# Expert tiles of at most 64 rows in two column groups, and no empty slots in the scatter-adds

### Which function is being tuned?

```python
shared = silu(x @ shared_wg.T) * (x @ shared_wu.T) @ shared_wd.T
scores = sigmoid(x @ gate_w.T)
topw, topi = top_k(scores, K); topw = topw / topw.sum(-1, keepdims=True)
...
buf = zeros((E, C, h)).at[e_flat, pos].set(xin, mode='drop')      # rows of each expert
g = silu(einsum('ech,eih->eci', buf, expert_wg))
u = einsum('ech,eih->eci', buf, expert_wu)
out_buf = einsum('eci,ehi->ech', g * u, expert_wd)
rows = out_buf[e_flat, pos]
routed = (rows.reshape(T, K, h) * topw[..., None]).sum(1)
return shared + routed
```

### What does the change do?

A tile of at most 64 rows takes another path. Its x is copied once, in float32, into 64 columns (xtf). Gate and up are then plain float32 matmuls of 64 columns of x against 256 columns of the weights, straight from the loaded buffer: half of the results goes to PSUM partitions 0 to 63, the other half to 64 to 127, in two column groups of TensorE. Down is done in the same way, 256 of the 512 output columns in each column group, so that a result row lies on two partitions, one half on each. Its scatter-add sends half rows of 1 KB, 128 of them, by a second table of row numbers (2n and 2n + 1) and weights. Every scatter-add, of a large tile too, now has a bounds check that leaves out the unused slots. The buffer of gate and up weights is released when gate and up of its item are done, and no longer when its low part is made. The weights are still split for every item. The items' table carries the kind of each tile (1 for large, 2 for small), and PE, DVE and POOL branch on it.

```diff
+HALF = P // 2
+TABLE = NR * E
...
+        self.xtf = [sb(f"xtf{i}_", [P, DC, HALF]) for i in range(2)]
...
-        guh, gul = ([sb(f"gu{n}{i}", [P, DC, 2 * I], F32R) for i in range(2)] for n in "hl")
+        guh = [sb(f"guh{i}", [P, DC, 2 * I], F32R) for i in range(2)]
...
-        tg = sb("slots_in", [P, NR, E, 2])
-        src, dst = sb("src_rows", [P, NR, E], I32), sb("dst_rows", [P, NR, E], I32)
+        tg = sb("slots_in", [P, 2, NR, E, 2])
+        src, dst = sb("src_rows", [P, NR, E], I32), sb("dst_rows", [P, 2, NR, E], I32)
+        upper = sb("upper", [P, 1])
...
+        gul = [sb(f"gul{i}", [P, DC, 2 * I], F32R) for i in range(2)]
...
+        half_rows = [a.rearrange("t (h n) -> (t h) n", h=2) for a in sums]
...
-                return nc.s_assert_within(self.more + half * E, 0, NR * E - 1, skip_runtime_bounds_check_because="only used where the item is valid")
+                return nc.s_assert_within(self.more if half else self.valid - 1, 0, 2 * TABLE - 1, skip_runtime_bounds_check_because="only used where the item is valid")
+
+            def kind(self, half):
+                return self.two if half else self.valid
...
-                sp.dma_start(tg[:, r, :, :], d.table.rearrange("(r p) e w -> p r e w", p=P)[:, r, :, :]).then_inc(s_slots[j], 16)
+                sp.dma_start(tg[:, 0, r, :, :], d.table.rearrange("(r p) e w -> p r e w", p=P)[:, r, :, :]).then_inc(s_slots[j], 16)
+            for j in range(2):
+                sp.dma_start(tg[j * HALF:(j + 1) * HALF, 1, :, :, :], d.table.rearrange("(r p) e w -> p r e w", p=P)[0:HALF, :, :, :]).then_inc(s_twice, 16)
...
-                        w_done(sp, "gu_low", its[k])
-                        sp.sem_inc(tick, 1)
+                        before(sp, "gu", its[k + 1])
                         load_gu(k % NW, es[k - part + 1])
...
-                nc.gpsimd.indirect_dma_start(sums[item.par], bass.IndirectOffsetOnAxis(ia[item.q][:, tile.half:tile.half + 1], 0), tile.ys[item.q][:, :], None,
-                                             compute_op=ALU.add).then_inc(s_added[item.par], 16)
+                rows = bass.IndirectOffsetOnAxis(ia[item.q][:, tile.half:tile.half + 1], 0)
+                with pool.If(item.kind(tile.half) < 2):
+                    nc.gpsimd.indirect_dma_start(sums[item.par], rows, tile.ys[item.q][:, :], None,
+                                                 bounds_check=T - 1, oob_is_err=False, compute_op=ALU.add).then_inc(s_added[item.par], 16)
+                with pool.Else():
+                    nc.gpsimd.indirect_dma_start(half_rows[item.par], rows, tile.ys[item.q][:, 0:D // 2], None,
+                                                 bounds_check=2 * T - 1, oob_is_err=False, compute_op=ALU.add).then_inc(s_added[item.par], 16)
...
-                                     scale=tg[:, :, :, :].rearrange("p r e w -> p (r e) w")[:, bass.ds(item.col(tile.half), 1), 1]).then_inc(tile.s["y_ready"], 1)
+                                     scale=tg[:, :, :, :, :].rearrange("p v r e w -> p (v r e) w")[:, bass.ds(item.col(tile.half), 1), 1]).then_inc(tile.s["y_ready"], 1)
...
+            act.wait_ge(s_twice, 32)
...
-                V.tensor_tensor(tile.xtl[item.par][:, :, :], xt_ps[tile.half][:, :].rearrange("p (c n) -> p c n", c=DC),
-                                tile.xth[item.par][:, :, :].bitcast(F32), ALU.subtract).then_inc(tile.s["xT_low"], 1)
-
-            def columns(table, item):
-                first = nc.s_assert_within(item.more, 0, (NR - 1) * E - 1, skip_runtime_bounds_check_because="only used where the item is valid")
-                return table[:, :, :].rearrange("p r e -> p (r e)")[:, bass.ds(first, 2, E)]
+                turned = xt_ps[tile.half][:, :].rearrange("p (c n) -> p c n", c=DC)
+                dve.sem_inc(tick, 1)
+                with dve.If(item.kind(tile.half) < (2 if tile.half else TABLE + 1)):
+                    V.tensor_tensor(tile.xtl[item.par][:, :, :], turned, tile.xth[item.par][:, :, :].bitcast(F32), ALU.subtract).then_inc(tile.s["xT_low"], 1)
+                with dve.Else():
+                    V.tensor_copy(tile.xtf[item.par][:, :, :], turned[:, :, 0:HALF]).then_inc(tile.s["xT_low"], 1)
...
             def gather_rows(item):
 
-                V.tensor_copy(ig[item.q][:, :], columns(src, item)).then_inc(s_ig, 1)
+                first = nc.s_assert_within((item.more & (TABLE - 1)) - E, 0, (NR - 1) * E - 1, skip_runtime_bounds_check_because="only used where the item is valid")
+                V.tensor_copy(ig[item.q][:, :], src[:, :, :].rearrange("p r e -> p (r e)")[:, bass.ds(first, 2, E)]).then_inc(s_ig, 1)
 
             def scatter_rows(item):
 
                 dve.wait_ge(s_go, item.i + (BIAS + 3))
                 dve.sem_inc(tick, 1)
-                V.tensor_copy(ia[item.q][:, :], columns(dst, item)).then_inc(s_ia, 1)
+                for half in range(2):
+                    ins = V.tensor_copy(ia[item.q][:, half:half + 1], dst[:, :, :, :].rearrange("p v r e -> p (v r e)")[:, bass.ds(item.col(half), 1)])
+                ins.then_inc(s_ia, 1)
...
+            V.tensor_scalar(two, left, float(P), None, ALU.is_gt)
+            V.tensor_scalar(kind0, left, float(HALF), None, ALU.is_le)
+            dve.drain()
+            V.scalar_tensor_tensor(kind1, left, float(P + HALF), two, ALU.is_le, ALU.mult)
+            V.scalar_tensor_tensor(col0, kind0, float(TABLE), at, ALU.mult, ALU.add)
+            dve.drain()
+            V.scalar_tensor_tensor(col1, kind1, float(TABLE), at, ALU.mult, ALU.add)
+            V.scalar_tensor_tensor(col0, col0, 1.0, valid, ALU.add, ALU.mult)
+            V.scalar_tensor_tensor(kind0, kind0, 1.0, valid, ALU.add, ALU.mult)
+            dve.drain()
+            V.tensor_scalar(col1, col1, float(E), None, ALU.add)
+            V.tensor_tensor(kind1, kind1, two, ALU.add)
...
+            dve.wait_ge(s_twice, 32)
+            V.tensor_scalar(tg[:, 1, :, :, 0], tg[:, 1, :, :, 0], 2.0, upper[:, 0:1], ALU.mult, ALU.add)
+            dve.drain()
+            V.tensor_copy(dst[:, 1, :, :], tg[:, 1, :, :, 0])
...
+            dve.wait_ge(d.s_kept, 16 * (SHA - KEEP))
             low_gu(0, 0, 0)
...
-                for c in range(DC):
-                    last = split_mm(gu_ps[tile.half][:, :], tile.xth[item.par], tile.xtl[item.par], guh[item.par], gul[item.par], c, DC)
-                last.then_inc(tile.s["gu"], 1)
+                with pe.If(item.kind(tile.half) < 2):
+                    for c in range(DC):
+                        last = split_mm(gu_ps[tile.half][:, :], tile.xth[item.par], tile.xtl[item.par], guh[item.par], gul[item.par], c, DC)
+                    last.then_inc(tile.s["gu"], 1)
+                with pe.Else():
+                    for c in range(DC):
+                        for a in range(2):
+                            out = gu_ps[tile.half][a * HALF:(a + 1) * HALF, :].rearrange("p (g n) -> p g n", g=2)[:, :, 0:P]
+                            w = wgu[item.w][:, c, :].rearrange("p (g a n) -> p g a n", g=2, a=2)[:, :, a, :]
+                            last = mm(out, tile.xtf[item.par][:, c, :], w, start=c == 0, stop=c == DC - 1)
+                    last.then_inc(tile.s["gu"], 1)
 
             def down(item, tile):
                 pe.wait_ge(s_wd[item.w], (item.wturn + 1) * 16)
                 done(pe, tile, "y_ready", item, 1)
                 done(pe, tile, "hT_copied", item)
-                for c in range(IC):
-                    last = mm(y_ps[tile.half][:, :], tile.ht[:, c, :], wd[item.w][:, c, :], start=c == 0, stop=c == IC - 1)
-                last.then_inc(tile.s["down"], 1)
+                with pe.If(item.kind(tile.half) < 2):
+                    for c in range(IC):
+                        last = mm(y_ps[tile.half][:, :], tile.ht[:, c, :], wd[item.w][:, c, :], start=c == 0, stop=c == IC - 1)
+                    last.then_inc(tile.s["down"], 1)
+                with pe.Else():
+                    for c in range(IC):
+                        for a in range(2):
+                            last = mm(y_ps[tile.half][a * HALF:(a + 1) * HALF, 0:D // 2], tile.ht[:, 0, c * HALF:(c + 1) * HALF],
+                                      wd[item.w][:, c, a * (D // 2):(a + 1) * (D // 2)], start=c == 0, stop=c == IC - 1)
+                    last.then_inc(tile.s["down"], 1)
```

More of the change, by code:

```diff
@@ L1247, in stage_b @@
         sgu_ps, sd_ps = (bank[2], bank[3], bank[4], bank[5]), y_ps
-        row, run = sb("row", [1, 7, P]), sb("run", [1, 3, P])
+        row, run = sb("row", [1, 12, P]), sb("run", [1, 3, P])
         half = sb("parity", [1, 2])
@@ L1259, in stage_b @@
         sums = (d.acc, d.acc1)
+        half_rows = [a.rearrange("t (h n) -> (t h) n", h=2) for a in sums]
         s_wgu = [sem(f"wgu_in{i}") for i in range(NW)]
         s_wd = [sem(f"wd_in{i}") for i in range(NW)]
-        s_go, s_gone = sem("scatter_begun"), sem("gather_begun")
+        s_go = sem("scatter_begun")
         s_w = {n: sem(n) for n in ("gu_high", "gu_low")}
```

(28 more changed lines are left out.)

### What did one profiled run look like?

How to read it: one execution, slowest core, us unless ns; L and a number is a source line. 1 busy time by engine, 2 the same in 40 slices (tenths; PEclk the granted TensorE clock), 3 DMA queues, 4 the chain that set the end, 5 groups by cost and what they waited for, 6 DMA issues and landing times. The chain is left out here.

```text
span 1294.3 us, 31761 instructions
## 1 busy us (share of the span) xinstructions
PE 1232.1 (95%) x9834; PEld 926.6 (72%) x9835; DVE 735.1 (57%) x1513; ACT 593.2 (46%) x1184; POOL 394.9 (31%) x312
## 2 busy tenths in 40 slices
PE   7999999999999999999999789999999999999993
PEld 5888787887877877877785447666677676667661
DVE  5354765756746657466556656656555555655550
ACT  2443443333434434344342165666655656656551
POOL 0001021030120110300203243457554755656442
PEclk8999999999999999999999999999999999999996
DMA  7632200210101102101012176999999999999886
GB/s 235 274 126 35 69 19 19 69 36 30 58 19 54 34 19 69 36 20 59 10 51 67 66 264 221 325 322 334 310 300 282 318 322 329 356 271 322 262 233 105
DMA packets 67657, 205.44 MB, mean 159 GB/s; under 512 B 16095, under 2 KB 18527, under 8 KB 57456
## 3 DMA queue, kind: packets, MB, share of 16 engines
q1 hardware_dynamic: 43680, 159.78, 34.2%
q0 software_dynamic: 23888, 44.40, 16.2%
HBM read 177.32 MB, written 37.03 MB: 166 GB/s over the span
## 5 line engine op out<-in xcount | busy, mean ns | idle before, releaser
L462 POOL TENSOR_TENSOR rstd<-vep,half 128x1 f32<-128x1 f32 x32 | 20.7, 647 | 555.9 <-DVE vep L639 555.9
L992 PE MATMUL bank<-ch,wkh 128*128 128x256 f32 x512 | 158.0, 309 | 4.8 <-DVE prob L764 2.5
L564 ACT ACTIVATE kt<-bank,colb 128x256 f32<-128x256 f32 x128 | 60.5, 473 | 222.3 <-PE bank L994 222.3
L1678 PE MATMUL ebank<-guh,xth 128*128 128x512 f32 x380 | 154.7, 407 | 1.4 <-DVE xtl L1558 0.8
L1553 DVE TENSOR_TENSOR gul<-wgu,guh 128x2048 fp32r<-128x2048 f32 x54 | 123.9, 2294 | 55.6 <-ACT guh L1469 47.8
L1397 POOL DMA_INDIRECT xg<-xn_rows,ig x95 | 122.8, 1293 | 86.2 <-issue 61.1
L1680 PE MATMUL ebank<-guh,xtl 128*128 128x512 f32 x380 | 149.1, 392 | 0.0
L1679 PE MATMUL ebank<-gul,xth 128*128 128x512 f32 x380 | 148.3, 390 | 0.0
L994 PE MATMUL bank<-ch,wkl 128*128 128x256 f32 x512 | 145.5, 284 | 0.0
L993 PE MATMUL bank<-cl,wkh 128*128 128x256 f32 x512 | 145.4, 284 | 0.0
L1708 PE MATMUL ebank<-wd,ht 128*128 128x512 f32 x292 | 134.3, 593 | 0.8 <-ACT ht L1454 0.8
(11 more groups left out here) (248 smaller groups left out, 2465.6 us busy)
## 6 DMA issues: line engine op xcount, KB each, us to landing
wgu<-in_egu SPq DMA_DIRECT2D x54, 1024.0 KB
wd<-in_edn SPq DMA_DIRECT2D x54, 512.0 KB
sgu<-in_egu SPq DMA_DIRECT2D x17, 1024.0 KB
craw<-in_ctx SPq DMA_DIRECT2D x32, 514.0 KB, 3.3
sdn<-in_edn SPq DMA_DIRECT2D x17, 512.0 KB
wqkv<-in_wqkv SPq DMA_DIRECT2D x1, 3072.0 KB, 18.4
second_sums<-x1b SPq DMA_DIRECT2D x9, 256.0 KB, 4.5
xa<-in_x SPq DMA_DIRECT2D x8, 256.0 KB, 2.7
```

What stands on the lines that cost most here:

```text
L992: mm(out, wkh[:, c, w], h[:, c, :], start=c == 0, stop=False)
L1678: mm(out, ah[:, c, :], bh[:, c, :], start=c == 0, stop=False)
```

### What were the times without the change?

| | |
|---|---|
| time, median of 3 runs | 1283.13 us (1280.06 to 1289.49) |
| span of the profiled execution | 1294.3 us |
| PE busy | 1232.1 us (95%) |
| DVE busy | 735.1 us (57%) |
| ACT busy | 593.2 us (46%) |
| POOL busy | 394.9 us (31%) |
| DMA moved | 205.44 MB |
| expert tiles (gathers in the page) | 95 |
| loads of expert weights (54 and 17 in the page) | 71 |

### What did the forecast say?

It took TensorE and DMA as two close limits in the expert loop, with DMA setting the pace once TensorE is faster: 1283 - 35 for unused slots + 2 for plan and table = 1250 us, range 1218 to 1282 us.

### Did it help?

Change in run time: +6.5%.

The changed kernel takes 1365.14 us (median; 1364.81 to 1367.98) and the kernel before 1282.03 us in the same comparison: the ratio is 1.0651, with a 95% interval from 1.0630 to 1.0672. It is 83 us slower.

A forecast was written before the change was run, and what follows sets the result against it.

The forecast's parts named there:

- the longer plan and second table: Ahead of the loop over the experts: the longer plan and second table cost 1 to 3 us.
- The step on TensorE: In the expert loop: gate, up and down of a small tile take 2.58 us, not 4.57; 30 small tiles, 60 us less.
- The step on DMA: Gathers and scatters in the loop: 3968 unused slots at 142 ns a packet go, 35 us of all 16 engines.
- DMA would set the pace: In the loop, once TensorE is faster: of the 60 us saved there only about 35 come out.
- The strongest way to the other side: Small tiles' column groups run in turn, 5.16 us for 4.57; with branches, later loads 25 us more: 1308 us; slower by over 1%: 0.08.
- The late release of the weights: In the loop: gate and up buffer released later, about two items ahead of its next use; may leave a few waits.

### Why was the prediction wrong?

The measured time is 1365.14 us against 1282.03 us before, where I had forecast 1250 us and allowed 1218 to 1282 us.

**The main cause.** The change makes the loop's code longer, on TensorE nearly twice: its body goes from 980 to 1828 instructions, VectorE's from 256 to 352, GpSimd's from 270 to 358. Bodies of the first sizes stayed on the engines, those of the second did not, and each round then had jumps that waited for code. With TensorE's new code added to the kernel before as a branch that is never taken, and nothing else, the time went from 1282.28 to 1350.64 us. With the bodies of the changed kernel cut to 1532, 296 and 286 instructions, by sending whole rows for every tile and doing down of a small tile as that of a large one, it fell from 1365.14 to 1274.39 us, although the small tiles' gain in down was given up (this kernel's sums for small tiles are wrong; it is for timing only). The branch alone costs nothing that can be seen: that kernel still has TensorE's branch around gate and up, and had no stall.

The Trainium skill says in Runtime: NRT & Kernel Launch, under Instruction fetch mechanics, that a taken branch whose target isn't in the current two pages forces a fetch before execution can go on. The traces agree on the wait: 4.5 to 8 us of TensorE at the start of a round, with instruction packets beside it. They don't agree on the two pages, which are 512 instructions by the same section: TensorE's bodies of 980 and 1532 instructions went back to their start with next to no packet. The same section of the Trainium skill also gives the engines other than TensorE room for 512 instructions; here 352 and 358 no longer stayed and 340 did. In both the measurement decides.

**The step that failed** was the account of what the change adds. I priced "the longer plan and second table" at 1 to 3 us and branches not at all in the likeliest case; the size of the loop's code was in no term. Waiting for code cost time in two places:
- the loop, 47.5 us longer (488.2 to 535.7 us). From 820 to 1240 us TensorE idles for 52.9 us in place of 3.9, and its clock averages 0.94 in place of 1.00, as it works at 1.2 GHz for some time behind each stall. In the whole loop it was busy for 36.6 us at that clock, which costs about 18 us, an estimate. The small tiles' gain is already taken off in these 47.5 us.
- behind the loop, 33.1 us more. Four of 13 rounds are empty; to get past them GpSimd waited for code eleven times, 2.3 to 3.4 us each.

The two add up to what was measured: TensorE's never taken code cost 68 us and the stretch behind the loop 33, together 101, and the changed kernel with all of its code but no tile counted as small took 98 us more than before (1380.45 us, one execution).

**The step on TensorE: a small tile takes 1.99 us less, 60 us in all.** The column groups do run side by side. Gate and up took 1.88 us (forecast 1.72, before 2.85), down 1.01 us (forecast 0.86, before 1.72), so 1.68 us less, and there were 29 small tiles (forecast 30): 49 us. The Trainium skill says in TensorEngine Tiling (Array Packing), under Key Properties, that tiles can load weights and run matmuls in parallel, and the trace agrees. The same section says that a change of the tiling mode drains the engine; next to gate and up of a small tile the four transposes of x behind took 1024.58 - 1024.09 = 0.49 us in place of 0.43, and the two of h ahead 1022.21 - 1021.90 = 0.31 us in place of 0.14 (1014.48 to 1014.62 us in the kernel before). That fits, but no run tested it; it takes 0.23 us a tile off the gain, a cost that my sum had at nothing. Of the 49 us only 15 were seen as time, by comparison with the changed kernel in which no tile counts as small (1380.45 us, one execution).

**The step on DMA: 3968 unused slots go, 35 us of all 16 engines, and these come out as time.** The size was right: the indirect transfers' queue fell from 16.2% of 1294.3 us (210 us) to 12.8% of 1363.5 us (175 us), and the bytes by 8.1 MB. That it fits to the us is in part luck: I took the mean of all packets of the queue, which still has 23888 packets, as many as before, so an unused slot goes on making a packet, of few bytes; and in the kernel with three short bodies, which sends whole rows, the queue took 12.9% of 1270.7 us (164 us), 46 less than before. That DMA would set the pace was wrong. The DMA share was 0.85 from 820 to 1240 us in the changed kernel, against 0.99; and without stalls, with the three short bodies, it was 0.91 while TensorE was busy for 411.5 of 420 us.

**The strongest way to the other side: column groups one after the other, 1308 us.** They run side by side; slower came from elsewhere. The late release of the weights did no visible harm: from 820 to 1300 us ScalarE waited 12.8 us for gate and up weights in the changed kernel, and 8.7 us before.

**The stalls overlap, and so do the cures.** With TensorE's body alone made short, the changed kernel took 1358.28 us, as TensorE now waited for VectorE's h (36.2 us from 820 to 1240 us); with GpSimd's alone, 1353.77 us, since VectorE was still in its empty rounds at the end of the span, 33.5 us after the merge's issue in place of 13.3. One by one they gave back 7 and 11 us, and together with VectorE's short body 91.

**What stays open.** Without any stall, and with gate and up alone in column groups, the kernel was 7.9 us faster than before (1274.39 against 1282.28 us). 29 x 0.97 = 28 us were taken out of TensorE's work; 4.6 us went to more idle time and 29 x 0.23 = 6.7 us to the slower transposes, and about 9 I can't place. VectorE's body was not cut or lengthened by itself, nor GpSimd's lengthened beyond the 326 instructions that stayed (1282.13 us), and the sizes at which a body ceases to stay are only bracketed. A version that keeps all of the small tiles' path and still has short bodies was not tried.

### What carries over to other kernels?

In a loop that is run on registers, count the instructions of its body on each engine before and after a change, a float32 matmul as four: a branch that is seldom or never taken can cost by its length alone. What counts is whether the body still stays: a never taken branch that took GpSimd's from 270 to 326 instructions cost nothing, one that took TensorE's from 980 to 1828 cost 68 us. Look at the instruction queues in the profile, as packets inside a loop that had none say that it is no longer resident. If several engines are over their limit, mend all of them before judging, and leave a loop when its list ends, since an empty round is only cheap as long as the code is at hand (no run tried this here).

### What did the runs show of the hardware?

- Resident in these runs: bodies of 1532 instructions on TensorE, 296 on VectorE, 326 on GpSimd, 340 on ScalarE. Not resident: 1828, 352 and 358.
- Code came in packets of 16 KB for TensorE and of 8 KB for GpSimd and VectorE. A jump to code that was not there cost GpSimd 2.3 to 3.4 us, and the start of a round TensorE 4.5 to 8 us.
- Once a body no longer fits, much more is loaded than the part that is over: TensorE's body of 1828 instructions is 296 longer than one that loaded next to nothing (2 packets), and it loaded 64 packets in 440 us, 1.05 MB, some nine in every round.
- A two-way branch around GpSimd's indirect DMA cost nothing that can be measured (ratio 0.9996) while its body stayed resident.
- Two column groups of 64 columns side by side: eight float32 matmuls of 256 columns in 1.88 us, four in 1.01 us, and 0.23 us more in the transposes next to gate and up.
- A slot that the bounds check leaves out of a scatter still makes a packet: 23888 on the queue before and after, with 44.40 and 36.30 MB.
